# Layer-2 mixer of a four-layer model: the selective scan with states on partitions, channels side by side, in chunks of 54 tokens

### What is the reference?

```python
def _L2_attn_ref(x, ...):
    ...
    sel = jax.nn.sigmoid((xn @ Wsel + bsel) * sel_gate)
    xn = xn * sel
    imp = jax.nn.sigmoid(xn @ Wimp + bimp)
    delta = jax.nn.softplus(dr @ Wdt + bdt)
    A = -jnp.exp(A_log)
    gate = jax.nn.sigmoid(xn @ Wg + bg)
    xn = xn * gate
    Bs = Bs * imp
    Cs = Cs * imp

    def step(h, inputs):
        dt, bt, ct, xt = inputs
        dA = jnp.exp(dt[:, :, None] * A)
        h = dA * h + dt[:, :, None] * bt[:, None, :] * xt[:, :, None]
        y = jnp.sum(h * ct[:, None, :], axis=-1)
        return (h, y)
    ...
    _, ys = jax.lax.scan(step, h0, seq)
    y = ys.transpose(1, 0, 2)
    ssm_out = (y + x * Dp) @ Wout
    x1 = x + HYBRID_RATIO * attn_out + (1.0 - HYBRID_RATIO) * ssm_out
```

### What was edited?

Partitions now hold the 128 states, and a row holds 8 channels side by side. The 512 tokens are cut into nine chunks of 54 and one of 26. A step is one group of 8 channels in one chunk: 16 groups by 10 chunks are 160 steps. Each channel has 55 places in a row (54 tokens and one ahead of them, with decay 0 and, as input, the state that the chunk before ended with), so a step scans 440 columns.

- The decay arguments A * delta come from a matmul: A and delta are cut into three bf16 parts each and laid out in blocks (8 channels by 9 products are 72 rows). ScalarE takes the exp in place in one of three PSUM banks.
- delta and u are stored to DRAM by chunk and loaded again, delta into the blocks and u as rows copied to all partitions. GpSimd multiplies the u rows by B.
- The sum over states is a matmul for each token: the weights are a 128x32 window with C of that token in one column, the moving operand is the state of all 128 channels at that token, and four tokens in a row go to four column groups of TensorE. The multiplication by C on VectorE and GpSimd and the adding matmuls are gone.
- The sums are read when the next chunk is scanned, so two buffers hold the states. The result has tokens on partitions and is turned back behind the last chunk.
- The attention tiles are spread over the 160 steps: 93 iterations from step 3 to step 153.

The diff, cut to its core:

```diff
-    OUTS, GROUP = 4, 32
-    PAIRS = N // 2
-
-    SUMMED, STATES, LOADS_IN, ROWS_OUT, INPUTS = 4, 4, 4, 3, 8
+    CHUNK, BANKS, INPUTS, ROWS_IN = 54, 3, 4, 4
+    CHANNELS = 8
+    GROUPS_D = P // CHANNELS
+    HALF_GROUPS = GROUPS_D // 2
+    BLOCK = CHANNELS * PARTS * PARTS
+
+    begins = list(range(0, T, CHUNK))
+    lengths = [min(CHUNK, T - t) for t in begins]
+    CHUNKS = len(begins)
+    STEPS = CHUNKS * GROUPS_D
...
+    FIRST, END = 3, STEPS - 6
...
+    steps = [[] for _ in range(STEPS)]
+    for t in range(ITERATIONS):
+        steps[FIRST + t * (END - FIRST) // ITERATIONS].append(t)
...
+    SPREAD = 32
+    SUM_FROM = 3
...
+    def tokens_read(s):
+
+        c, g = divmod(s, GROUPS_D)
+        if c == 0 or g < SUM_FROM:
+            return range(0)
+        n, share = lengths[c - 1], GROUPS_D - SUM_FROM
+        return range((g - SUM_FROM) * n // share, (g - SUM_FROM + 1) * n // share)
...
+        sel_bias = sb("sel_bias", [P, 1])
+        uT, BT, CT = sb("uT", [P, T]), sb("BT", [P, T]), sb("CT", [P, T])
+        A_blocks = sb("A_blocks", [P, GROUPS_D, N], BF16)
+        delta_blocks = sb("delta_blocks", [P, 2, CHANNELS, HALF_GROUPS * CHUNK], BF16)
+        u_row = sb("u_row", [P, ROWS_IN, CHANNELS * CHUNK])
+        inputs = sb("inputs", [P, INPUTS, CHANNELS * (CHUNK + 1)])
+        C_apart = sb("C_apart", [P, SPREAD - 1 + CHUNK * SPREAD])
...
-        state = [spent[0][:, 2 * i:2 * i + 2, :] for i in range(STATES)]
...
-        sel_bias = sb("sel_bias", [P, 1])
-        BC = spent[0][:, 6:8, :]
-        deltaT, uT = sb("deltaT", [P, T]), sb("uT", [P, T])
-        parts = sb("parts", [P, PARTS, T], BF16)
...
-        in_row, out_row = sb("in_row", [P, LOADS_IN, 2, T]), sb("out_row", [P, ROWS_OUT, T])
-        inputs = spent[1]
-        row_store = nc.dram_tensor("l2a_row_store", (2, N, T), F32, kind="Internal").ap()
-
-        decay = m.psum[:, 0:2, :]
-        score_bank, shifted_bank, total = m.bank[3], m.bank[2], m.bank[7]
+        imp, gate_g = spent[0][:, 0, :], spent[0][:, 1, :]
...
+        y_rows, attT = exps[:, 0, :], exps[:, 1, :]
+
+        u_store = nc.dram_tensor("l2a_u_store", (P * T,), F32, kind="Internal").ap()
+        delta_store = nc.dram_tensor("l2a_delta_store", (PARTS * P * T,), BF16, kind="Internal").ap()
+        A_store = nc.dram_tensor("l2a_A_store", (PARTS, CHANNELS, GROUPS_D, N), BF16, kind="Internal").ap()
+
...
+        score_bank, shifted_bank, y_bank = m.bank[3], m.bank[4], m.bank[7]
...
+        def states(c):
+
+            n = GROUPS_D * CHANNELS * (lengths[c] + 1)
+            return (both_halves if c % 2 == 0 else later)[:, 0:n].rearrange("p (d s) -> p d s", s=lengths[c] + 1)
...
+        def decay(s):
+
+            return bank[s % BANKS][:, 0:at_step(s)[3]]
+
+        def input_row(s):
+
+            return inputs[:, s % INPUTS, 0:at_step(s)[3]]
...
+                def arguments(s):
+                    c, g, n, _ = at_step(s)
+                    half, at = divmod(g, HALF_GROUPS)
+                    if s >= BANKS:
+                        pe.wait_ge(scanned, s - BANKS + 1)
+                    if at == 0:
+                        pe.wait_ge(delta_loaded[half], 16 * CHANNELS * (c + 1))
+                    nc.tensor.matmul(apart(decay(s), n)[:, :, 1:], A_blocks[0:BLOCK, g, :],
+                                     delta_blocks[0:BLOCK, half, :, at * n:(at + 1) * n], start=True, stop=True).then_inc(args_made, 1)
+
+                def sum_token(c, i):
+                    j, in_tile = divmod(begins[c] + i, P)
+                    k, r = divmod(in_tile, 4)
+                    at = SPREAD - 1 + SPREAD * i - k
+                    return nc.tensor.matmul(y_bank[SPREAD * r:SPREAD * (r + 1), j * P:(j + 1) * P], C_apart[:, at:at + SPREAD],
+                                            states(c)[:, :, i + 1], start=(k == 0), stop=(k == SPREAD - 1), tile_position=(0, SPREAD * r))
...
                 pe.wait_ge(scan_inputs, 1)
+                pe.wait_ge(A_loaded, 16 * CHANNELS)
+                for s in range(2):
+                    arguments(s)
...
-                def spread_out(p):
-                    if p:
-
-                        pe.wait_ge(read, p)
-                    if p >= busy and p not in SHARED:
-                        pe.wait_ge(top_ready, TILES)
-                    if 2 * p % GROUP == 0:
-                        pe.wait_ge(rows_grouped[2 * p // GROUP], 16 * PARTS)
-                    rows = out_rows(p)
-                    for i in range(1 if p in SHARED else 2):
-                        ins = spread(2 * p + i, rows[:, i, :])
-                    ins.then_inc(out_spread, 1)
-
-                def add(p):
-                    pe.wait_ge(read, p + 1)
-                    if p in SHARED:
-                        pe.wait_ge(pool_read, SHARED.index(p) + 1)
-                    for i in range(2):
-                        ins = nc.tensor.matmul(total[:, :], m.ident[:, :], products[:, p % SUMMED, i, :],
-                                               start=(p == 0 and i == 0), stop=(p == PAIRS - 1 and i == 1))
-                    ins.then_inc(summed, 1)
...
-                for p, step in enumerate(steps):
-                    if step:
-                        scores(step[0] + 1)
-                        attend(step[0])
-                    if p + 1 < PAIRS:
-                        spread_out(p + 1)
-                    if p == FIRST - 1:
-                        pe.wait_ge(read, FIRST)
-                        scores(0)
-                    for t in step[1:]:
+                for s, step in enumerate(steps):
+                    if s + 2 < STEPS:
+                        arguments(s + 2)
+                    for t in step:
                         scores(t + 1)
                         attend(t)
-                    if p:
-                        turn_queries(p)
-                        add(p - 1)
+                    if s == FIRST - 1:
+                        scores(0)
+                    turn_queries(s + 1)
+                    c = s // GROUPS_D - 1
+                    if s % GROUPS_D == SUM_FROM and c >= 0:
+                        pe.wait_ge(C_placed, c + 1)
+                    for i in tokens_read(s):
+                        ins = sum_token(c, i)
+                    if s % GROUPS_D == GROUPS_D - 1 and c >= 0:
+                        ins.then_inc(chunk_read, 1)
                 pe.wait_ge(heads_ready, KV)
                 for j in range(NT):
                     ins = nc.tensor.transpose(value_bank[0][:, j * P:(j + 1) * P], att[:, j, :], m.ident[:, :])
                 ins.then_inc(att_turned, 1)
-                add(PAIRS - 1)
+                pe.wait_ge(C_placed, CHUNKS)
+                pe.wait_ge(scanned, STEPS)
+                for i in range(lengths[-1]):
+                    ins = sum_token(CHUNKS - 1, i)
+                ins.then_inc(y_made, 1)
+                for j in range(NT):
+                    pe.wait_ge(y_copied, j + 1)
+                    nc.tensor.transpose(bank[j][:, 0:P], y_rows[:, j * P:(j + 1) * P], m.ident[:, :]).then_inc(y_turned, 1)
...
-                def decays(p):
-                    for i in range(2):
-                        n = 2 * p + i
-                        if p:
-
-                            act.wait_ge(scanned, 2 * (p - 1) + (i + 1 if by_row(p - 1) else 2))
-                        nc.scalar.activation(decay[:, i, 1:T], deltaT[:, 1:T], ACT.Exp, scale=w['L2_A'][:, n:n + 1]).then_inc(decay_ready, 1)
+                def decays(s):
+                    c, g, n, _ = at_step(s)
+                    act.wait_ge(args_made, s + 1)
+                    slots = apart(decay(s), n)
+                    if g < BANKS and (c == 0 or lengths[c - 1] != n):
+                        nc.scalar.activation(slots[:, :, 0], m.ones[:, 0:CHANNELS], ACT.Copy, scale=0.0)
+                    nc.scalar.activation(slots[:, :, 1:], slots[:, :, 1:], ACT.Exp).then_inc(decay_ready, 1)
+
+                def carry(s):
+                    c, g, n, _ = at_step(s)
+                    if c == 0:
+                        return
+                    act.wait_ge(scanned, s - INPUTS + 1)
+                    last = states(c - 1)[:, g * CHANNELS:(g + 1) * CHANNELS, lengths[c - 1]]
+                    nc.scalar.activation(apart(input_row(s), n)[:, :, 0], last, ACT.Copy).then_inc(carry_ready, 1)
+
+                def place_C(c):
+                    if c:
+                        act.wait_ge(chunk_read, c)
+                    places = C_apart[:, SPREAD - 1:].rearrange("p (i z) -> p i z", z=SPREAD)
+                    nc.scalar.activation(places[:, 0:lengths[c], 0], CT[:, begins[c]:begins[c] + lengths[c]], ACT.Copy).then_inc(C_placed, 1)
...
                 for p, step in enumerate(steps):
-                    if p + 1 < PAIRS:
-                        decays(p + 1)
+                    if p + 2 < STEPS:
+                        decays(p + 2)
+                    if p + 3 < STEPS:
+                        carry(p + 3)
```

(245 more changed lines are left out.)

78 lines of the change are left out of this document (28 added, 50 removed).

### Where does the old version spend its time?

How to read it: one execution, slowest core, us unless ns; L and a number is a source line. 1 busy time by engine, 2 the same in 40 slices (tenths; PEclk the granted TensorE clock), 3 DMA queues, 4 the chain that set the end, 5 groups by cost and what they waited for, 6 DMA issues and landing times. The chain is left out here.

```text
span 887.3 us, 10993 instructions; the slowest of 8 cores (878.8 to 887.3 us)
## 1 busy us (share of the span) xinstructions
PE 638.2 (72%) x3061; PEld 383.1 (43%) x3071; DVE 631.6 (71%) x1685; ACT 438.7 (49%) x1336; POOL 325.9 (37%) x351
## 2 busy tenths in 40 slices
PE   4599859948752787988898967678961097793485
PEld 1457743235721332333333323435641097793174
DVE  4821256454357999999998893587857999997644
ACT  3253237812235544555556532266645888885022
POOL 1000000002102999999998670100014971044100
PEclk8889968957965799999999998798985555555655
DMA  8510060000005999999897640000000000000100
GB/s 266 157 27 1 1 190 1 1 0 1 1 0 160 220 209 190 209 198 193 198 182 175 165 67 0 1 0 1 2 1 1 1 1 2 1 1 0 48 1 13
DMA packets 27078, 64.01 MB, mean 72 GB/s; under 512 B 3708, under 2 KB 6664, under 8 KB 26888
## 3 DMA queue, kind: packets, MB, share of 16 engines
q1 hardware_dynamic: 27016, 63.30, 30.8%
HBM read 62.11 MB, written 0.79 MB: 71 GB/s over the span
## 5 line engine op out<-in xcount | busy, mean ns | idle before, releaser
L1542 POOL TENSOR_TENSOR L_W<-l2a_in_row,l2a_uT 128x512 f32<-128x512 f32 x128 | 160.6, 1282 | 38.5 <-DVEq L1718 38.3
L1760 DVE TENSOR_TENSOR_SCAN L_W<-psum,L_W 128x1024 f32<-128x1024 f32 (+1 forms) x82 | 147.1, 1813 | 14.0 <-ACT psum L1484 10.5
L2364 DVE TENSOR_TENSOR_SCAN psum<-psum,l3a_ring 128x42 f32<-128x42 f32 (+1 forms) x768 | 131.8, 236 | 1.0 <-POOL l3a_ring L2303 0.8
L1382 PE MATMUL psum<-l2a_products,ident 128*128 128x512 f32 x256 | 126.0, 616 | 0.3
L2292 ACT ACTIVATE l3a_ring<-psum 128x21 f32<-128x21 f32 (+1 forms) x768 | 117.8, 191 | 16.7 <-DVE psum L2364 3.2
L1484 ACT ACTIVATE psum<-l2a_deltaT,side_by_side 128x511 f32<-128x511 f32 x128 | 83.7, 683 | 64.0 <-DVE L_W L1760 63.9
L2270 PE MATMUL psum<-l3a_ring,L_W 128*128 128x64 f32 x384 | 82.6, 407 | 44.2 <-ACT l3a_ring L2292 44.2
L2270 PEld LDWEIGHTS psum<-l3a_ring,L_W 128*128 128x128 f32 x384 | 82.1, 333 | 45.2 <-issue 34.0
L1567 POOL TENSOR_TENSOR l2a_products<-L_W,l2a_out_row 128x512 f32<-128x512 f32 x51 | 64.8, 1271 | 23.3 <-DVE L_W L1760 22.0
L1045 POOL CAST l1b_ones<-ones 128x128 bf16<-128x128 f32 x1 | 0.3, 291 | 185.3 <-SPq L954 185.3
L1382 PEld LDWEIGHTS psum<-l2a_products,ident 128*128 128x128 f32 x256 | 48.1, 195 | 45.4 <-issue 39.4
(11 more groups left out here) (565 smaller groups left out, 1189.4 us busy)
## 6 DMA issues: line engine op xcount, KB each, us to landing
l2a_in_row<-l2a_row_store SPq DMA_DIRECT2D x64, 512.0 KB, 5.6
l2a_out_row<-l2a_row_store SPq DMA_DIRECT2D x51, 256.0 KB, 5.6
side_by_side<-in_side_by_side_dram SPq DMA_DIRECT2D x1, 2321.0 KB
L_W<-in_L_ffn_W_dram SPq DMA_DIRECT2D x1, 2048.0 KB
L_W<-in_L_ffn_wi_dram SPq DMA_DIRECT2D x1, 2048.0 KB, 11.5
l0a_wmod<-in_L_wmod_dram SPq DMA_DIRECT2D x4, 384.0 KB, 8.4
l3b_mask<-_ffn_attention_mask_dram SPq DMA_DIRECT2D x1, 1024.0 KB, 6.7
turned<-in_turned_dram SPq DMA_DIRECT2D x1, 512.0 KB, 7.1
```

The lines of the kernel that those rows point to most:

```text
L1382: ins = nc.tensor.matmul(total[:, :], m.ident[:, :], products[:, p % SUMMED, i, :], start=(p == 0 and i == 0), stop=(p == PAIRS - 1 and i ...
L1542: nc.gpsimd.tensor_tensor(inputs[:, n % INPUTS, :], in_row[:, p % LOADS_IN, n % 2, :], uT[:, :], ALU.mult)\
L1760: nc.vector.tensor_tensor_scan(state[p % STATES][:, rows, :].rearrange(both), decay[:, rows, :].rearrange(both), inputs[:, at + rows.start ...
L2364: nc.vector.tensor_tensor_scan(pre[c][:, own, :].rearrange(flat), decay[:, own, :].rearrange(flat), ring[:, t % RING, own, :].rearrange(fl ...
```

### How fast was the old version?

| what | value |
|---|---|
| time, median of 3 runs | 889.04 us (886.38 to 924.52) |
| the profiled execution's own time | 889.07 us |
| its span on the slowest core | 887.3 us (cores 878.8 to 887.3) |
| VectorE busy over the span | 631.6 us (71%) |
| TensorE matmuls busy over the span | 638.2 us (72%) |
| ScalarE busy over the span | 438.7 us (49%) |
| GpSimd busy over the span | 325.9 us (37%) |
| DMA, 16 engines | 64.01 MB, mean 72 GB/s |

### What was expected?

The prediction took VectorE to bound the loop and summed 889 us, less 36 us of VectorE work, plus 17 us of waits, stores and tail, to 870 us, range 845 to 915 us.

### Did it help?

Change in run time: +7.8%.

| | before | after |
|---|---|---|
| median of the runs | 887.71 us (4 runs) | 967.33 us (952.31 to 975.00, 4 runs) |
| ratio, after to before | | 1.0777, 95% interval 1.0665 to 1.0888 |
| the profiled execution's own time | 889.07 us | 974.71 us |
| its span on the slowest core | 887.3 us | 973.0 us |

The change made the kernel slower by 7.8%, some 69 us (59 to 79 by the interval).

What follows compares the result with a forecast made beforehand.

Steps and rivals of the forecast that it cites:

- VectorE's own work: In the loop, VectorE loses the 50.5 us multiplication by C, scans go from 147 to 162 us, maxima stay 43: gains about 36 us.
- The small stores ahead of the fifth row 4 us: Before the fifth row, the small stores were given 4 us of added waiting.
- the copied rows: DMA traffic of the copied rows: 35 MB, less than before at 180 GB/s.
- Waits in the chain scan, argument matmul, exp: In the loop's chain over three banks, tight where TensorE also has a score tile and tokens: 5 us more than now.
- The tail, 8 us: At the kernel's end, the last 26 tokens with copies and turning were given 8 us.
- The strongest way to a slower kernel: 512 narrow matmuls don't overlap; TensorE sets a 1.7 us step instead of 1.4; loop 270 us, kernel about 920 us.
- None should pass VectorE: In the loop, GpSimd (some 170 us for inputs), ScalarE, TensorE and the copied rows were all expected to stay below VectorE.

### Why was the prediction wrong?

The main cause of the slower time is that SyncE, which issues every DMA of the loop, one behind another, was given 371 of them around and in the loop instead of 129, most of them small, and rows that GpSimd and then VectorE need stood behind the small ones. Two kinds of small DMAs can be left out: 36 stores of u and delta for chunks 1 to 9 at the start of the loop, and 144 loads of delta, in sets of eight, within it. Without the stores the kernel took 928.8 us (1.042 of before); without the loads as well, 897.6 us (1.008), where the changed kernel has 1.078. Both together are 62 of the 69 us, give or take 10. For the stores it is shown that the number and shape of the issues makes up most of the stall and that their packets add to it: with each of the 36 cut to a single row, one scan's wait at the start fell from 29.5 to 6.8 us. For the loads the split is read from the traces alone: the copied rows of u land 3.8 us after their issue with the loads in place and 3.4 us without, and the matmuls that use delta waited only 5.6 us for it to land.

- **VectorE's own work: right.** The forecast took 162 us for the scans, and they took 158.5; the multiplication by C, 50.5 us, is gone; the maxima are as they were. VectorE's busy time in the loop fell from 232 to 196 us, the 36 us that were forecast. That VectorE would bound the loop did not come true: it was busy 191 of the 262 us behind the first stall.
- **"The small stores ahead of the fifth row 4 us": the step that failed most.** The fifth row is the first copied row of u that SyncE sends for behind the stores. The prediction gives no working for the 4 us; the stores' 0.59 MB at the 180 GB/s of the kernel before would take 3.3 us, an estimate that counts bytes alone. The scan that needs the row waited 29.5 us. SyncE spent 23.2 us issuing the 36 DMAs at about 0.6 us each, 16.5 of them within that wait, and the row then took some 12 us to land behind their packets. Without the stores the kernel was 32 us faster.
- **The loads of delta: not in the sum.** They are 7.6 KB each and were not weighed. Eight take SyncE 5.8 us, at 0.68 us each, and while it issues them no row of u is sent for; with four rows of lead GpSimd runs dry. Leaving them out gave another 30 us on top of the stores. The prediction said of the copied rows only that they are 35 MB, less than before. They are 33.6 MB, where before copied 46.9, and the DMA engines were in fact busy 43% instead of 79% of the time on core 5; but this compares the wrong limit.
- **Waits in the chain scan, argument matmul, exp, "5 us more than now": too small.** In each step a matmul makes the decay arguments, ScalarE takes their exp and VectorE scans, over three banks of PSUM. Without the stores and the loads VectorE still waited 28 us for the exp behind the argument matmul, 19 us for TensorE's sums at chunk borders and 8 us for inputs, 55 us in all, where its scans waited 14 us in the kernel before (core 5 of each). That is 41 us more and not 5. The granted clock in the loop was 0.80 (0.88 without the small DMAs), where it had been 0.98 before, on core 5 each time; that it made these waits is argued and not shown.
- **The tail, 8 us: too large.** From the last scan to the sum with the attention's output it took 8.3 us (585.8 to 594.1 on core 5), before 6.8 (528.6 to 535.4), so 1.5 us more.
- **The sum closes with the measured terms.** As an estimate, 870 us less 4 for the stores and 6.5 for the tail, plus 36 for the waits, is 896 us, which is 1.008 of before; the 62 us of the small DMAs lead to 958 us, 1.078 of before.
- **The strongest way to a slower kernel: right side, wrong mechanism.** It said that narrow matmuls that don't overlap would set a step of 1.7 us. The step was 1.68 us (262 us for 156 steps), which is luck: four tokens, eight instructions, took 0.66 us, and with nearly all sums left out the kernel fell only from 1.078 to 1.067 of before, within the noise. With the small DMAs also gone, leaving the sums out changed nothing (1.011 against 1.008), with 32 us less of busy matmuls and a granted clock of 0.58 instead of 0.88, at which an argument matmul took 510 instead of 385 ns. "None should pass VectorE" missed for TensorE, by busy time in those 262 us: 218 against 191 us.

What stays open: how the last 26 us, from 896 (1.008 of before) to the forecast 870, divide between the lower clock and the order of TensorE's work. No run held the clock up with the sums gone, and none moved the sums away from the chunk borders. That moving some issues to another engine would bring the gain back was not tried either. The Trainium skill, in "DMA: Bandwidth & Descriptors", "Rules for kernel authors", says that spreading DMAs over several issuing engines brings no bandwidth and "only saves sequencer issue time". In this kernel that time is the very thing that was short: the DMA engines were busy 43% of the loop. The Trainium skill's rule in the same section of "DMA: Bandwidth & Descriptors", to coalesce many small transfers into a large one, fits these runs, though none of them joined transfers: leaving out 180 small DMAs of at most 27 KB gave 62 us.

### What carries over to other kernels?

Count DMA instructions in each engine's order, not only bytes: here each of the changed kernel's took its issuer 0.32 to 0.68 us, and a row that the critical engine needs waits for all that are issued ahead of it. Compare the longest run of issues with the lead of the buffers: four rows at 1.5 us a step cover 6 us, less a landing of 3.6 us, and a set of eight loads took 5.8. And do not price a removal of matmuls at the clock of the run before: here TensorE with less to do was granted 0.58 instead of 0.88, its other matmuls took longer, and the kernel's time stayed where it was.

### What did the runs show of the hardware that was not expected?

- The issue of a DMA on SyncE went with the shape and not with the bytes: 0.32 us at best for a row copied to 128 partitions, with 216 KB in the changed kernel and with 512 KB in the one before, 0.58 us for 128 rows of 108 bytes, 0.25 us for a single such row, and 0.68 us for nine rows of 864 bytes (7.6 KB).
- Small packets delayed a later load on the same queue: the landing of a row of u had a median of 3.6 us, but the four sent for behind 4,608 small packets took 11.7 to 12.8 us, and 3.2 to 4.0 us where the same 36 stores had one row each.
- The granted clock went with TensorE's load: 0.50 (the lower level, 1.2 GHz, throughout) in the stretch at the start with 5.6 of 40 us busy, a mean of 0.80 of 2.4 GHz over the 262 us behind it, and 0.58 instead of 0.88 when the token sums were taken out of the loop (both times without the small DMAs).
